# Odd strips' chunks in the raw weights' slots, ScalarE's order, the cross term, and a later second load of A21

## The diff under test

Strip 1's, 3's, 5's and 7's three chunks go to the three slots `w_raw` of the raw weights' ring, and their T2 to the start of `x_raw`; strip 1's chunks are loaded one by one as the last three weights have been split. A21's second load stands behind the last weight in the queue's list. ScalarE seeds the first late bank and rounds strip 0's T2 ahead of the second C11 stage; in the loop it rounds T4 at the start of its own strip and seeds the third bank ahead of the rounding of B22. VectorE makes the next strip's sums earlier and posts later. TensorE does `early(6)` ahead of the turn of the cross matrix and `early(7)` ahead of the cross term.

```diff
--- before.py
+++ after.py
@@ -129,7 +129,7 @@
         ops_s4 = at("ops_s4", xs4_at, [P, 2, 2, KQ, P], F32R)
         ops_a12 = at("ops_a12", xa12_at, [P, 2, 2, KQ, P], F32R)
         g_part = at("g_part", xa12_at + 4 * 2 * 2 * KQ * P, [P, RANK])
-        quads1 = at("quads1", x_raw_at, [P, 4, KQ, P])
+        t2_odd = at("t2_odd", x_raw_at, [P, KQ, P])
         ops_x = at("ops_x", x_raw_at + 4 * KQ * TOK, [P, 2, 2, KQ, P], F32R)
 
         ident = ident_r[:].bitcast(F32)
@@ -291,7 +291,10 @@
 
         first_slots = [ops_s4[:, 0], ops_s4[:, 1]]
         slots = [w_ops[:, 0], w_ops[:, 1], w_ops[:, 2], ops_a12[:, 0], ops_a12[:, 1], ops_x[:, 0], ops_x[:, 1]]
-        quads = [quads0, quads1]
+
+        def quad(s, i):
+
+            return quads0[:, i] if s % 2 == 0 else w_raw[:, i] if i < 3 else t2_odd[:]
 
         def quad_chunk(s, i):
 
@@ -300,8 +303,7 @@
 
         def late_raw(s, i):
 
-            q = quads[s % 2]
-            return (q[:, 3], q[:, 0], q[:, 2], q[:, 1], q[:, 3])[i]
+            return quad(s, (3, 0, 2, 1, 3)[i])
 
         def quad_diagonals(s):
 
@@ -353,13 +355,10 @@
                 sp.dma_start(early_raw(j)[:], w_t[early_chunk(j)]).then_inc(raw_landed[ring(j)], 16)
 
             def load_quad(s, i):
-                sp.dma_start(quads[s % 2][:, i], w_t[quad_chunk(s, i)]).then_inc(quad_landed[s % 2][i], 16)
+                sp.dma_start(quad(s, i), w_t[quad_chunk(s, i)]).then_inc(quad_landed[s % 2][i], 16)
 
             def load_quads(s):
-                if s == 1:
-                    sp.wait_ge(s_ready, 2 * (S1 + 1))
-                else:
-                    sp.wait_ge(t_ready, LATE * (s - 1))
+                sp.wait_ge(t_ready, LATE * (s - 1))
                 for i in range(3):
                     load_quad(s, i)
 
@@ -420,9 +419,6 @@
             sp.dma_start(bias_sb[:], bias_t).then_inc(bias_landed, 16)
             load_raw(10)
             load_raw(11)
-
-            sp.wait_ge(s_summed, sums_until(S3, 1))
-            sp.dma_start(a11, x_t[:, 0:KQ, H:TOK]).then_inc(s1_begun, 16)
             sp.wait_ge(product_done, STRIPS)
             load_quad(0, 0)
             load_raw(12)
@@ -431,9 +427,15 @@
             load_quad(0, 2)
             load_raw(14)
             load_raw(15)
+
+            sp.wait_ge(s_summed, sums_until(S3, 1))
+            sp.dma_start(a11, x_t[:, 0:KQ, H:TOK]).then_inc(s1_begun, 16)
             for i in range(STAGE):
                 store_c11(i)
-            load_quads(1)
+                if i < 3:
+
+                    sp.wait_ge(w_ready, 13 + i)
+                    load_quad(1, i)
             store_c11(STAGE)
             store_c11(STAGE + 1)
             load_quads_2()
@@ -704,14 +706,14 @@
             copy_g(1)
             round_z1(1)
             round_g(3)
+            seed_u1(0)
+            round_t(0, T2)
             stage_c11(1)
             seed_p1(6)
             copy_g(2)
-            round_t(0, T2)
             round_w(14)
             round_g(4)
             round_w(15)
-            seed_u1(0)
             stage_c11(2)
             seed_p1(7)
             round_t(0, T3)
@@ -751,22 +753,17 @@
                 stage_c21(s - 1)
                 seed_u2(s)
                 copy_g(STRIPS + s - 1)
-                if s == 1:
-                    round_t(1, T4)
+                round_t(s, T4)
                 if more:
                     round_t(s + 1, T2)
                     round_t(s + 1, T1)
                 save_p5(s)
-                if s == 1:
-                    seed_u3(s)
+                seed_u3(s)
                 if more:
                     round_t(s + 1, B22)
-                if s > 1:
-                    seed_u3(s)
                 if more:
                     seed_u1(s + 1)
                     round_t(s + 1, T3)
-                    round_t(s + 1, T4)
             copy_g(2 * STRIPS - 1)
             stage_c21(STRIPS - 1)
 
@@ -884,8 +881,7 @@
 
             def sum_t(s, i):
 
-                q = quads[s % 2]
-                b11, b12, b22, t2 = q[:, 0], q[:, 1], q[:, 2], q[:, 3]
+                b11, b12, b22, t2 = (quad(s, n) for n in range(4))
                 for n in ((0, 1), (2,), ())[i]:
                     dve.wait_ge(quad_landed[s % 2][n], 16 * (s // 2 + 1))
                 if i < 2:
@@ -989,12 +985,12 @@
             rest_t(0, T1)
             sum_s(S4, 0)
             sum_s(S4, 1)
+            sum_t(1, 0)
             rest_t(0, T4)
             rest_g(7)
             rest_s(S4, 0)
             rest_s(S4, 1)
             rest_t(0, B22)
-            sum_t(1, 0)
             sum_t(1, 1)
             rest_t(1, T2)
             rest_t(1, T1)
@@ -1002,21 +998,23 @@
             sum_g(0)
             rest_t(1, B22)
             rest_t(1, T3)
-            rest_t(1, T4)
             sum_t(2, 0)
             for s in range(1, STRIPS):
                 more = s + 1 < STRIPS
+                if s == 1:
+                    rest_t(1, T4)
+                elif more:
+                    sum_t(s + 1, 0)
+                if more:
+                    sum_t(s + 1, 1)
                 if s > 1:
                     rest_t(s, T4)
-                    if more:
-                        sum_t(s + 1, 0)
                 if more:
-                    sum_t(s + 1, 1)
+                    rest_t(s + 1, T2)
+                    rest_t(s + 1, T1)
                 post(s - 1, 0)
                 post(s - 1, 1)
                 if more:
-                    rest_t(s + 1, T2)
-                    rest_t(s + 1, T1)
                     sum_t(s + 1, 2)
                 if s == 1:
                     sum_g(s)
@@ -1057,7 +1055,7 @@
                     nc.gpsimd.tensor_tensor(at_, at_, ident, ALU.add).then_inc(p2_diagonal_added, 1)
             for s in range(STRIPS):
                 for i, tile in (((0, 0), (1, 1)) if 2 * s < KQ else ((2, 1),)):
-                    at_ = quads[s % 2][:, i, (2 * s + tile) % KQ]
+                    at_ = quad(s, i)[:, (2 * s + tile) % KQ]
                     pool.wait_ge(quad_landed[s % 2][i], 16 * (s // 2 + 1))
                     nc.gpsimd.tensor_tensor(at_, at_, ident, ALU.add).then_inc(quad_diagonal_added, 1)
                 if s == 0:
@@ -1217,12 +1215,12 @@
             pe.wait_ge(A0_ready, 2)
             z_part(z_banks[0], xa12, KQ, HX, False).then_inc(z_done[0], 1)
             early(5)
+            early(6)
             turn_c()
-            early(6)
+            early(7)
             pe.wait_ge(cross_cleared, 1)
             pe.wait_ge(c_ready, 1)
             cross_term(0)
-            early(7)
             early(8)
             pe.wait_ge(z2_seeded, 1)
             pe.wait_ge(s_ready, 2 * (S3 + 1))
```

## What the kernel has to compute

```python
x = x + einsum('bnr,bor->bno', einsum('bni,bri->bnr', x, B[id0]), A[id0])
base  = einsum('bsi,oi->bso', x, weight) + bias
delta = einsum('bsr,bor->bso', einsum('bsi,bri->bsr', x, lora_a[id1]), lora_b[id1])
x = x + base + scale[id1][:, None, None] * delta
# x: (8, 512, 2048) float32, weight: (2048, 2048) float32, rank 16
```

## Baseline

| what | before |
|---|---|
| time, median of 3 runs | 206.95 us (206.93 to 207.26) |
| profiled execution: its own time; span of its slowest core | 207.4 us; 205.6 us |
| spans of the 8 cores | 202.1 to 205.6 us |
| TensorE (PE) busy | 194.3 us, 94% |
| VectorE (DVE) busy | 140.5 us, 68% |
| ScalarE (ACT) busy | 102.3 us, 50% |
| GpSimd (POOL) busy | 30.6 us, 15% |
| HBM read, written | 32.39 MB, 4.19 MB |

### One profiled run, no edit

One profiled execution on the slowest core, in us unless ns is written; L12 is line 12 of the kernel. 1 busy time (PEld: TensorE's weight loads), 2 busy tenths in 40 slices (PEclk: granted clock), 3 DMA queues, 4 the chain that ended last, 5 costly groups with the idle time before them and its releaser, 6 DMA issues.

```text
span 205.6 us, 3735 instructions; the slowest of 8 cores (202.1 to 205.6 us)
## 1 busy us (share of the span) xinstructions
PE 194.3 (94%) x1497; PEld 188.1 (91%) x1497; DVE 140.5 (68%) x174; ACT 102.3 (50%) x175; POOL 30.6 (15%) x39
## 2 busy tenths in 40 slices
PE   7899999799999799979999999999999999999994
PEld 5689998799999799968999999999899999999994
DVE  1546584799985786979795892794596596694411
ACT  2455583697266686664272480371372372373301
POOL 4120000124400100302020010040032033040000
PEclk9999999999999999999999999999999999999999
DMA  5999999999998528957397396099099089016102
GB/s 103 282 299 223 292 316 281 304 334 270 285 256 163 96 67 169 331 186 128 104 207 177 96 246 148 0 257 229 2 248 235 6 280 209 26 54 102 55 24 77
DMA packets 18545, 36.83 MB, mean 179 GB/s; under 512 B 1984, under 2 KB 12224, under 8 KB 18464
## 3 DMA queue, kind: packets, MB, share of 16 engines
q1 hardware_dynamic: 16128, 30.43, 51.3%
q0 software_dynamic: 2400, 6.16, 17.0%
HBM read 32.39 MB, written 4.19 MB: 178 GB/s over the span
## 4 chain that ended last, share of the span: by engine, by line
PE 45%; DMA 27%; DVE 10%; ACT 9%; issue 6%; POOL 1%; SPq 1%; DVEq 0%; ACTq 0%
PE bank L1078 14%; DMA quads<-w_t 14%; PE bank L1082 13%; PE bank L1080 13%; DMA w_raw<-w_t 12%; DVE quads L896 5%; ACT w_ops L604 2%; ACT ops_a L604 2%; ACT w_ops L489 2%; DVE w_ops L776 2%; DVE ops_a L776 1%; PE bank L1093 1%; ACT ops_x L604 1%; PE bank L1150 1%; PE bank L1152 1%
## 5 line engine op out<-in xcount | busy, mean ns | idle before, releaser
L1078 PE MATMUL bank<-xa,w_ops 128*128 128x272 f32 (+1 forms) x152 | 44.5, 293 | 0.4 <-ACT bank L629 0.4
L1082 PE MATMUL bank<-xa,w_ops 128*128 128x272 f32 (+1 forms) x152 | 43.6, 287 | 0.0
L1080 PE MATMUL bank<-xa,w_ops 128*128 128x272 f32 (+1 forms) x152 | 43.6, 287 | 0.0
L896 DVE TENSOR_TENSOR quads<-quads 128x1024 f32<-128x1024 f32 x24 | 31.7, 1321 | 1.1
L1078 PE MATMUL bank<-xs,w_ops 128*128 128x272 f32 (+1 forms) x112 | 32.2, 288 | 0.0
L1082 PE MATMUL bank<-xs,w_ops 128*128 128x272 f32 (+1 forms) x112 | 32.0, 286 | 0.0
L1080 PE MATMUL bank<-xs,w_ops 128*128 128x272 f32 (+1 forms) x112 | 32.0, 286 | 0.0
L776 DVE TENSOR_TENSOR w_ops<-quads,w_ops 128x1024 fp32r<-128x1024 f32 x18 | 21.9, 1224 | 12.2 <-ACT w_ops L604 12.1
L604 ACT CAST w_ops<-quads 128x1024 fp32r<-128x1024 f32 x18 | 18.7, 1051 | 22.5 <-DVE quads L896 12.6
L1078 PEld LDWEIGHTS bank<-xa,w_ops 128*128 128x128 f32 x152 | 28.6, 188 | 1.3 <-DVE w_ops L776 0.6
L1080 PEld LDWEIGHTS bank<-xa,w_ops 128*128 128x128 f32 x152 | 28.8, 190 | 0.0
(11 more groups left out here) (125 smaller groups left out, 445.0 us busy)
## 6 DMA issues: line engine op xcount, KB each, us to landing
quads<-w_t SPq DMA_DIRECT2D x24, 512.0 KB, 7.4
w_raw<-w_t SPq DMA_DIRECT2D x12, 512.0 KB, 9.5
x_raw<-x_t SPq DMA_DIRECT2D x16, 256.0 KB, 10.4
out_t<-stage SPq DMA_DIRECT2D x32, 128.0 KB, 6.7
quads<-w_t POOLq DMA_DIRECT2D x8, 512.0 KB, 6.2
raw_s<-w_t SPq DMA_DIRECT2D x3, 512.0 KB, 9.4
x_raw<-x_t SPq DMA_DIRECT2D x1, 1024.0 KB, 10.0
x_raw<-x_t POOLq DMA_DIRECT2D x1, 1024.0 KB, 11.7
```

Of the source, the lines that this page charges most:

```text
L896: nc.vector.tensor_tensor(to, p, r, op).then_inc(t_summed, 1)
L1078: nc.tensor.matmul(bank_[:, at_], op[:, 0, k], x_op[:, k, 0, at_], start=fresh and k == 0, stop=False, skip_group_check=not fresh)
L1080: nc.tensor.matmul(bank_[:, at_], op[:, 0, k], x_op[:, k, 1, at_], start=False, stop=False, skip_group_check=not fresh)
L1082: return nc.tensor.matmul(bank_[:, at_], op[:, 1, k], x_op[:, k, 0, at_], start=False, stop=stop and k == KQ - 1, skip_group_check=not fresh)
```

## A guess before measuring

TensorE was taken to bound the kernel, 194.3 of 205.6 us busy. Gains of 1.5 + 1.2 + 1.0 + 0.4 = 4.1 us, less 0.5 us for A21, gave 3.6 us net and 203.4 us, range 201.9 to 206.0.

## On the chip

Slower: a run takes 1.2% more time than it did.

The kernel became slower: 209.25 us median against 206.93 us, ratio 1.0124 with a 95% interval of 1.0087 to 1.0160. A faster kernel, 203.4 us, had been forecast. In two of the runs further down (strip 1's chunks held back, first time; the posts put back) cores 4 to 7 had a granted clock of 0.85 to 0.90 throughout, in the kernel before as well, so these two are compared by cores 0 to 3 alone.

A forecast was written before the change was run, and what follows sets the result against it.

The forecast's parts named there:

- The landing of S1: S1's raw sum, after A21's load and GpSimd's accumulating load, was estimated to land at 69 to 71 us.
- the late load: A21's load moved from 38 us to behind the last weight, about 52 to 54 us; 0.5 us charged against the gain.
- TensorE was to need S1 some 3 us after ScalarE could first round it: At S1's rounding: TensorE needs that operand some 3 us later than ScalarE first could round it.
- The way to the slower side: Both A21 transfers take 13 us or more, ScalarE stands before the C11 turns, TensorE loses over 4 us; 207.5 us, slower 0.09.
- ScalarE was to reach S1 at 69.4 us: ScalarE would come to round S1's raw sum near 69.4 us, that is 72.2 us less 2.8 us.
- The later posts should stay hidden: In the loop ScalarE and VectorE have slack, so VectorE's later posts were to cost nothing; no size given.
- 0.4 us was to be won at seed_u3: Of TensorE's 0.7 us wait for seed_u3, 0.4 us goes, as it no longer follows the B22 rounding.
- The waits that were to go: Four TensorE waits: cross matrix, seed of the first late bank, second strip's T2 remainder, seed_u3; 4.1 us together.
- the cross matrix's wait: Turning the cross matrix waits 1.5 us for VectorE; with early(6) ahead of it all 1.5 us should go.
- the 1.3 us for the seed of the first late bank: That TensorE wait ends after two ScalarE roundings; with seed_u1 and the T2 rounding earlier, 1.2 us should go.
- the 1.4 us for strip 1's T2 remainder: That TensorE wait follows two VectorE sums; earlier chunks take one sum out of the chain, for 1.0 us.
- the 4.1 us that were summed up before A21's load: Gain from the four TensorE waits, 1.5 + 1.2 + 1.0 + 0.4 us, before 0.5 us was taken off.

## Afterwards

### Why the prediction was wrong

**The main cause.** A21's second load went behind the last weight, where the same change had also put strip 1's weight chunks beside it. S1's raw sum landed as late as 78.85 us, and ScalarE, which works through its list in order, stood in front of S1's rounding. Behind that rounding in the list was a copy that TensorE needed before its next turn, a small matmul for the rank product. On the slowest core ScalarE stood 6.52 us and TensorE 5.60 us, and the fall of TensorE's granted clock behind the wait cost some 1.3 us more. With that load alone put back to its old place the changed kernel took 204.33 us, ratio 0.9903, where the whole change took 209.25 us, ratio 1.0124. The Trainium skill states the order too ("PSUM — Partial Sum Buffer", Engine vs sequencer instructions: the queues of ScalarE, VectorE and GpSimd are strictly first in, first out); the trace agrees, with 0.91 to 0.92 us between ScalarE's wait and TensorE's on all five cores that had both.

**The landing of S1 was put at 69 to 71 us, and the late load priced at 0.5 us; that step failed.** A21 took 6.1 to 8.9 us from an issue at 53.5 to 55.6 us (52 to 54 us forecast), and the accumulating load 9.4 to 14.3 us from 59.9 to 64.5 us, so S1 was rounded from 71.8 us on at the earliest core and from 78.85 us at the last. The sum of the times before, 74 to 75.5 us, lies inside that, and the estimate talked it down because the queue would be emptier. For A21 itself it was (10.0 us in the kernel before, on the core that was read). For the accumulating load it was not: strip 1's chunks ran beside it. In the kernel before with nothing but A21's load moved, the accumulating load took 9.3 to 11.1 us and ScalarE waited at most 2.0 us; in the changed kernel with the chunks held back until S1 had landed, 9.3 to 11.0 us and at most 2.5 us. So the late issue alone already brings S1 too late on some cores, up to 74.2 us, and the rest of the 6.52 us on the worst one came with the chunks beside the load. The Trainium skill says that transfers started by different engines end up on the same 16 DMA engines and interleave ("DMA: Bandwidth & Descriptors", Issuing engines are not separate DMA queues); the 14.3 us on the core that finished last, against 11.1 us at most without the chunks, agree with it.

**TensorE was to need S1 some 3 us after ScalarE could first round it; that step failed as well.** This slack was counted to the product that reads S1, and that product had even more: on core 2, where ScalarE did not have to wait for S1, S1's remainder was done at 75.45 us and the product began at 80.07 us. What ran out first was the copy for a turn right behind S1 in ScalarE's list, which had 0.91 us. In the kernel before with the load moved alone 1.7 of 2.0 us were still hidden and no change of the time was clear of the noise (ratio 1.0026, 0.9997 to 1.0055). The other parts of the change brought TensorE to that turn earlier, which took 0.8 us of the slack, and lengthened the load: neither part costs what both cost together. The way to the slower side had been described with this order in ScalarE's list, at 207.5 us, with a chance of slower of 0.09: the mechanism was seen, its odds were not. It asked for 13 us or more from both transfers; one of them on one core was enough.

**ScalarE was to reach S1 at 69.4 us; it did not.** 2.8 us, about what TensorE was to win ahead of it, had been taken off the 72.2 us of the kernel before. ScalarE came there at 70.5 to 72.6 us, against 71.4 to 72.6 us before: on core 7 it stood 2.01 us in front of the rounding of T3, which waits for a sum of VectorE that had not moved. This miss cost nothing: S1 landed later than that on most cores, and an earlier ScalarE would only have waited longer.

**"The later posts should stay hidden" failed.** The posts are VectorE's last steps for one of the two output tiles of the strip before. 0.4 us was to be won at seed_u3, the seed of a strip's third bank by ScalarE; a wait of 1.3 to 1.8 us came instead, on all cores. At strip 1 VectorE does two remainders ahead of the posts, the save of the fifth product waits for the posts (2.32 us on core 0 of the changed kernel with A21's load put back), and seed_u3 stands behind that save in ScalarE's list. With the posts put back as well no core waited for seed_u3, and the slowest of cores 0 to 3 had 200.0 us against 204.1 us before; with the posts left late 202.5 against 204.4.

**The waits that were to go did go.** Of the cross matrix's wait nothing is left, nor of the 1.3 us for the seed of the first late bank (seed_u1), nor of the 1.4 us for strip 1's T2 remainder, of which only 1.0 had been counted; with the chunks held back, and VectorE's first sum of strip 1 back in its old place, that one was there again on all eight cores. Two sizes were off. The 1.5 us at the cross matrix was the slowest core's; in that execution of the kernel before, four cores of eight had it, at 0.5 to 1.5 us. And TensorE, come earlier, met a new wait of 0.9 to 1.1 us at the turn in the early product before the last: the copy that it needs stands behind that same late rounding of T3. With A21's load put back the kernel won 2.2 us (204.33 against 206.50 us in the same session), not the 4.1 us that were summed up before A21's load.

**The time is that of the slowest of eight cores.** The median of the dies went from 203.6 and 204.0 us to 202.1 and 202.2 us, but S1's landing spreads over 7 us from core to core, and the prediction was made on one core's rows. An added wait on a transfer is paid at its worst of eight.

### What to carry to other kernels

Before a load is moved later, find every entry that stands behind its consumer in the consumer's engine's list: the slack is that of the most urgent of them, not of the product that reads the data. Count it with TensorE earlier by what the other parts of the change win, and price the transfers at their worst core and with what the change puts beside them. Where several edits go in together, time the risky one by itself and left out: here one of them turned a gain of 1.0% into a loss of 1.2%.

### What the runs showed of the hardware

After the 5.6 us in which TensorE waited, its granted clock was at the lower of its two levels, 1.2 GHz, for about 3 us. Stretches of 1 us of core 7 of the changed kernel (stretch, its length, busy time of TensorE, its weight loads, VectorE, ScalarE, GpSimd; then granted clock, DMA share, GB/s):

```profile
81.00:82.00 1.00, 0.85 (x4) 0.88 (x5) 1.00 (x2) 1.00 (x4) 0.00 (x0) 0.50 0.00 0
82.00:83.00 1.00, 1.00 (x7) 1.00 (x6) 0.94 (x3) 0.56 (x2) 0.00 (x0) 0.50 0.38 131
83.00:84.00 1.00, 1.00 (x6) 1.00 (x6) 1.00 (x2) 0.00 (x0) 0.00 (x0) 0.50 0.00 0
84.00:85.00 1.00, 1.00 (x10) 1.00 (x9) 1.00 (x2) 0.59 (x2) 0.00 (x0) 0.97 0.00 0
```

Matmuls with 272 columns started 0.226 us apart there, against 0.125 us before the wait; the twelve from 81.28 to 84.09 us took 2.81 us where 1.5 us would have done, so the wait cost 1.3 us more than its length. The clock fell in the same way behind the 3.03 us wait of core 3 (0.54 from 79 to 82 us) and not behind the 2.44 us of core 1 (1.00). The length of the wait alone does not tell: with the chunks held back until S1 had landed the clock fell to 0.50 behind waits of 2.46 us (core 0) and 1.82 us (core 1), and not behind the 2.62 us wait that core 1 had 26 us earlier. The Trainium skill has the rule that the array's clock is throttled by default and that activity releases it ("TensorE: Matmul & The Clock Gate", Part 1); these rows agree.

An accumulating load of 1 MB took 9.4 to 14.3 us in the changed kernel, where the plain load of 1 MB ahead of it took 6.1 to 8.9 us, and the core on which it took longest was the one that set the time. In the kernel before, at another time and beside other transfers, the two were nearly alike: 9.8 to 11.7 us and 10.0 to 12.8 us.
